# A graph network on one core: table sums on VectorE and normalising on ScalarE, two banks for the spread rates, and an earlier start of the filter

## The chip, the cores and the metric

The kernel runs on one core of a Trainium2 chip. The metric is the device time of one execution in microseconds, the median of several executions. The engines named below are TensorE (PE; its weight loads are a row of their own, PEld), VectorE (DVE), ScalarE (ACT), GpSimd (POOL) and SyncE (SP). SP and POOL issue the transfers; the indirect ones, with an index for each row, are POOL's.

## The reference

There are 12,500 nodes and 212,500 edges, 128 features, float32. `src` and `dst` are the ends of an edge.

```python
h = jnp.maximum(_layernorm(x), 0.0)
f = (softplus(edge_attr @ W1 + b1) - log(2)) @ W2 + b2           # one row an edge
x = x + segment_sum(h[dst] * f, src, N)
h = jnp.maximum(_layernorm(x), 0.0)

def conv(h, basis, comp, root, bias):                            # twice, relu between
    W = einsum('rb,bio->rio', comp, basis)                       # 8 relations, 4 bases
    seg = dst * 8 + edge_type
    agg = segment_sum(h[src], seg, N * 8)
    cnt = segment_sum(1, seg, N * 8)
    mean = agg / max(cnt, 1)
    return einsum('nri,rio->no', mean, W) + h @ root + bias

x = x + conv(relu(conv(h, ...)), ...)
```

## The kernel before

The nodes lie in 98 blocks of 128 (49 pairs), the edges in 416 groups of 512 (four columns of 128), 1661 columns in all. Each engine has its own stream of instructions, written out in one function for each stage and engine, and semaphores order them; there is no scheduler. The stages follow each other:

- `prepare` normalises the first blocks, sorts, and loads the weights. SP also loads the edge features of groups 0 and 1 into `so.edges`.
- `filter_layer`. In its first part, `plain()`, 252 groups are taken in order. A software pipeline of one step for each group: SP loads `edges`, the row numbers `low` and the window rows `win`; PE turns the edges and multiplies them with W1 and W2; ACT and DVE make the softplus and the place of each message; POOL scatters four columns to `msg_dram` (L1593). In the first 200 steps SP also issues `clear`, a transfer of 128 KB of zeros to one of the four accumulators `acc_dram`. At step 1 DVE runs `same_partition` (L1383 to L1391), which marks over all 1008 columns which of the previous columns of a group hold the same block. In the second part, `adding()`, POOL scatter-adds 163 groups into `acc_dram` (L1608), and the messages of the first part are summed in units (`unit`).
- `make_table`, below called the table stage, makes `h`, the normalised and rectified node table. For each pair of blocks SP loads three of the accumulators and POOL the fourth (`loaded`, the tile `made`; four buffers). PE adds them to `xs` in a bank: five products with the identity for each block, one for `xs` and four for the accumulators. ACT copies the bank back to `xs`; DVE takes statistics (`bn_stats`, `bn_aggr`); ACT makes the reciprocal deviation with Ln and Exp for two blocks at a time; DVE subtracts and multiplies; ACT rectifies; POOL stores the pair. DVE clears the ring of sums of the convolution (`hacc`) and makes the relation weights `wrel` beside it. Two banks are used in turn.
- `convolve`, twice (`which` 0 and 1). POOL gathers the columns (L2108), PE sums each against one-hot rows (L2120), DVE adds the sum into a ring (L2217). When a group closes a block, the block is finished: `turn_rows` transposes its own rows, `spread_rates` spreads 1/count over the partitions in two halves of 512 columns by a product (L2147), DVE weighs each half (`weigh`, L2232), PE mixes (`mix`: root L2135, bias L2136, eight relations L2139), and the result is stored or added to `xs`. In the first convolution (`COUNTED`) the counts go out and back by transfers of SP (`fetch_counts`, `keep_rates`), and a block's work lies `LATER` = 2 groups behind; in the second `LATER` = 0. The last three closings are in groups 410, 415 and 416, so two blocks are left when the gathers end.

The order of PE's block work in a convolution is this loop:

```python
for group in range(NG + 8):
    if group < NG:
        sum_columns(group)
    for t in closing_at(group - LATER):
        spread_rates(t, 1)
    for t in closing_at(group + 1 - LATER):
        turn_rows(t)
        spread_rates(t, 0)
    for t in closing_at(group - LATER - 1):
        mix(t)
```

## Time and profile before

| | |
|---|---|
| runs | 6958.81, 6961.69, 6962.61 us; median 6961.69 |
| the profiled execution | 6960.78 us, of which its span 6959.0 |
| PE busy | 5444.0 us, 78% of the span |
| POOL busy | 5221.3 us, 75% |
| DVE busy | 4258.5 us, 61% |
| ACT busy | 1961.7 us, 28% |
| first scatter of the filter | 90.56 us from the span's start |
| table stage | 2604.4 to 2746.05 us |
| first convolution | 2746.05 to 4858.1 us |
| second convolution | 4858.1 us to the end |

The span is the time from the first to the last recorded instruction; the execution's own time is 1.8 us more. The busy shares are averages over stages that have different limits, so the stages are read apart.

### The profile page before, as it was taken

How to read it: one execution, taken by the hardware profiler on the slowest of the kernel's cores; microseconds unless marked ns; L12 is line 12 of the kernel's file. 1: busy time of each engine (PE TensorE's matmuls, PEld its weight loads, DVE VectorE, ACT ScalarE, POOL GpSimd, SP SyncE). 2: the span in 40 equal slices, each digit the busy share in tenths (PEclk: the TensorE clock that was granted, in tenths of full speed). 3: DMA queues.
4: the chain of work that ended last, by engine and by line, in shares of the span. 5: the costliest groups of instructions: out<-in, count | busy, mean ns of one | idle time of the engine just before them, and what ended most of it. 6: DMA issues, size and time to landing. Idle time of an engine off the chain costs nothing. (4 is left out here: it accounts for less than half of the span.)

```text
span 6959.0 us, 125297 instructions
## 1 busy us (share of the span) xinstructions
PE 5444.0 (78%) x31388; PEld 4230.5 (61%) x31388; DVE 4258.5 (61%) x13384; ACT 1961.7 (28%) x3891; POOL 5221.3 (75%) x5105
## 2 busy tenths in 40 slices
PE   5788888788888867888888888776777777777777
PEld 4666666677767757665656556554555555555555
DVE  7767777678888865565665666665444444444444
ACT  5666666544444434111111111111000000000000
POOL 4777777788888885777777777776777777777776
PEclk9999999999999988666666666777555555666666
DMA  6767676599999976222222222222222222222222
GB/s 182 183 182 185 182 184 161 151 190 189 191 190 189 191 142 205 59 60 60 60 60 60 60 60 60 61 60 51 58 59 59 59 60 59 59 59 59 59 60 53
DMA packets 816681, 750.03 MB, mean 108 GB/s; under 512 B 126421, under 2 KB 719249, under 8 KB 815637
## 3 DMA queue, kind: packets, MB, share of 16 engines
q1 hardware_dynamic: 578020, 401.11, 22.5%
q0 software_dynamic: 237296, 340.25, 21.8%
q8 instruction: 276, 4.52, 0.3%
q14 instruction: 459, 3.76, 0.2%
q10 hardware_dynamic: 630, 0.39, 0.0%
HBM read 574.58 MB, written 165.86 MB: 106 GB/s over the span
## 5 line engine op out<-in xcount | busy, mean ns | idle before, releaser
L2108 POOL DMA_INDIRECT got<-h_dram,etcol x3322 | 3141.9, 946 | 1050.4 <-issue 1006.8
L2217 DVE SCALAR_TENSOR_TENSOR hacc<-bank,hacc 128x256 f32 (+1 forms) x3322 | 1184.0, 356 | 1927.2 <-PE bank L2120 790.6
L2120 PE MATMUL bank<-share,got 128*128 128x128 f32 x4436 | 1096.6, 394 | 512.8 <-DMA got<-h_dram,etcol 442.3
L2120 PEld LDWEIGHTS bank<-share,got 128*128 128x128 f32 x4436 | 913.9, 278 | 958.7 <-DMA got<-h_dram,etcol 722.0
L1593 POOL DMA_INDIRECT msg_dram<-total,idx x1008 | 974.1, 966 | 332.1 <-issue 273.9
L1608 POOL DMA_INDIRECT acc_dram<-total,idx x653 | 1023.0, 1567 | 209.3 <-issue 194.4
L2147 PE MATMUL bank<-rcnt,chosen 7*128 7x512 f32 (+45 forms) x784 | 720.1, 1016 | 212.3 <-issue 186.2
L2173 ACT ACTIVATE hacc<-ones_f 128x2048 f32<-128x2048 f32 (+1 forms) x196 | 290.8, 1484 | 1931.8 <-DVE umade L2232 1931.8
L2120 PE MATMUL bank<-hot,got 128*128 128x128 f32 x2208 | 548.2, 394 | 248.9 <-DMA got<-h_dram,etcol 212.3
L2120 PEld LDWEIGHTS bank<-hot,got 128*128 128x128 f32 x2208 | 454.2, 278 | 470.6 <-DMA got<-h_dram,etcol 340.1
L2198 DVE TENSOR_SCALAR share<-iota_f,dstcol 128x128 f32<-128x128 f32 x2218 | 668.8, 302 | 18.6 <-PEq L1952 13.1
L2139 PE MATMUL bank<-wrel,umade 128*128 128x128 f32 x3136 | 672.0, 401 | 0.7 <-DVE umade L2232 0.7
L2139 PEld LDWEIGHTS bank<-wrel,umade 128*128 128x128 f32 x3136 | 621.4, 303 | 41.2 <-issue 35.9
L2169 ACT ACTIVATE flat<-bank 128x128 f32<-128x128 f32 x196 | 54.4, 278 | 1571.9 <-PE bank L2129 1556.3
L1107 PEld LDWEIGHTS bank<-w,soft 128*128 128x128 f32 x3328 | 465.8, 202 | 45.9 <-issue 29.1
L1107 PE MATMUL bank<-w,soft 128*128 128x128 f32 x3328 | 467.7, 286 | 0.0
L1353 DVE SCALAR_TENSOR_TENSOR soft<-bank,neg_b,log1p 128x512 f32<-128x512 f32 x416 | 311.5, 749 | 223.6 <-ACT log1p L1229 222.0
L1098 PE MATMUL bank<-edges_t,w 128*128 128x512 f32 x830 | 430.2, 600 | 2.9 <-DVE soft L1353 2.9
L1123 PE MATMUL bank<-win,to_edge 128*128 128x128 bf16 x4992 | 367.6, 226 | 40.0 <-DVE total L1357 36.2
L1123 PEld LDWEIGHTS bank<-win,to_edge 128*128 128x128 bf16 x4992 | 327.8, 102 | 60.0 <-DVE total L1357 47.0
L2147 PEld LDWEIGHTS bank<-rcnt,chosen 7*128 7x128 f32 (+45 forms) x784 | 181.0, 285 | 296.1 <-issue 294.2
L1175 PEld LDWEIGHTS bank<-msg,same 128*128 128x128 f32 x1312 | 166.8, 198 | 310.8 <-issue 309.4
(263 smaller groups left out, 8117.3 us busy)
## 6 DMA issues: line engine op xcount, KB each, us to landing
edges<-in_edge_attr SPq DMA_DIRECT2D x415, 256.0 KB
unit<-msg_dram SPq DMA_DIRECT2D x616, 129.0 KB
got<-h_dram,etcol POOLq DMA_INDIRECT x3322
low<-rows_dram SPq DMA_DIRECT2D x164, 256.0 KB
win<-split_dram SPq DMA_DIRECT2D x416, 96.0 KB
low<-rows_dram SPq DMA_DIRECT2D x252, 128.0 KB
acc_dram<-zeros SPq DMA_DIRECT2D x200, 128.0 KB
made<-acc_dram SPq DMA_DIRECT2D x147, 128.0 KB, 3.3
```

The source lines that it names most:

```text
L1098: nc.tensor.matmul(bank_z[s.slot(2, 1) if two_banks else 0][:, :], g.w1[:, :], edges_t[s.slot(2, 1)][:, :], start=True, stop=True).then_in ...
L1107: ins = nc.tensor.matmul(bank_e[:, j * F:(j + 1) * F], soft[k][:, j * P:(j + 1) * P], g.w2[:, :], start=False, stop=True, skip_group_check ...
L1123: ins = nc.tensor.matmul(bank[:, j * F:(j + 1) * F], to_edge[k][:, j, :], win[s.slot(NE, 2)][:, part * F:(part + 1) * F], start=windows.ow ...
L1353: v.scalar_tensor_tensor(soft[k][:, :], bank_z[k if two_banks else 0][:, :], g.neg_b1[:, 0:1], log1p[k][:, :], ALU.max, ALU.add).then_inc( ...
L1593: pool.indirect_dma_start(g.msg_dram[:, :], bass.IndirectOffsetOnAxis(ap=idx[k][:, j:j + 1], axis=0), total[k][:, j, :], None).then_inc(s_ ...
L1608: pool.indirect_dma_start(g.acc_dram[j][:, :], bass.IndirectOffsetOnAxis(ap=idx[k][:, j:j + 1], axis=0), total[k][:, j, 0:F], None, comput ...
L2108: pool.indirect_dma_start(got[k][:, j, :], None, g.h_dram[which][:, :], bass.IndirectOffsetOnAxis(ap=source[:, c:c + 1], axis=0)).then_inc ...
L2120: ins = nc.tensor.matmul(columns[j][:, 0:P], got[k][:, j, :], equal, start=True, stop=True)
L2139: ins = nc.tensor.matmul(to, weighted[t % 2][:, r * P:(r + 1) * P], g.wrel[which][:, r * F:(r + 1) * F], start=False, stop=r == R - 1)
L2147: nc.tensor.matmul(bank_s, chosen[t % 2][0:t + 1, :], rates_all[0:t + 1, half * HALF:(half + 1) * HALF], start=True, stop=True).then_inc(s ...
L2198: v.tensor_scalar(hot[group % NHOT][:, j, :], g.iota_f[:, :], g.dstcol[:, c:c + 1], None, ALU.is_equal).then_inc(s_node, 1)
L2217: v.scalar_tensor_tensor(to, columns[j].rearrange("p (a n) -> p a n", n=NARROW), 1.0, to, ALU.mult, ALU.add).then_inc(s_sum, 1)
```

## The change

It has three parts, which do not touch each other.

1. *Start of the filter.* `FETCHED` = 4 buffers of edge features are loaded in the preparation, after the root and bias weights. The 200 clears start at step 6 (`CLEAR_FROM`). `same_partition` takes a range of columns: at step 1 it does the first 16 groups (64 columns), and at steps 4 to 8 one of its five parts each for the other columns.
2. *Table stage.* PE sums only the four accumulators. DVE adds the bank to `xs`, and no longer subtracts and multiplies, nor clears the ring. In place of this it makes a shift (minus mean times reciprocal deviation) for a pair. ACT no longer copies the bank; it clears the ring (Copy with scale 0) and rectifies with scale and shift in one instruction from `xs`. The lags of the pipeline grow: Ln and Exp of pair q at step 2q+3, the shift at 2q+5, ReLU at 2q+6, and there are eight buffers for the rectified rows.
3. *Convolution.* Each half of the spread rates has a bank of its own (6 and 7), and the turned rows lie in the upper part of banks 4 and 5. Both halves are spread one after the other, the mix comes a group earlier, and so do store and adding. SP fetches the counts of the closing block ahead of the storing of the previous group's rates, with one semaphore for even and one for odd blocks.

```diff
+FETCHED = 4
+FIRST_RANGE = 16
+CLEAR_FROM = 6
...
+            for k in range(2, FETCHED):
+                sp.dma_start(so.edges[k][:, :, :], edge_attr[k * GE:(k + 1) * GE, :].rearrange("(j p) f -> p j f", j=TG)).then_inc(so.s_edges[k], 16)
...
-                if isinstance(s.i, int) and s.c < 2:
+                if isinstance(s.i, int) and s.c < FETCHED:
...
-                    if s.c < TG * g.NCLEAR:
-                        clear(s.c // TG, s.c % TG)
+                    if CLEAR_FROM <= s.c < TG * g.NCLEAR + CLEAR_FROM:
+                        clear((s.c - CLEAR_FROM) // TG, (s.c - CLEAR_FROM) % TG)
...
                     if s.c == 1:
-                        same_partition(chain)
+                        mark_pairs(chain)
+                        for part in range(2 * TG - 3):
+                            same_partition(chain, 0, FIRST_RANGE * TG, part)
+                    if 4 <= s.c < 4 + 2 * TG - 3:
+                        same_partition(chain, FIRST_RANGE * TG, g.NTA, s.c - 4)
...
-                nc.tensor.matmul(bank, g.ident[:, :], g.xs[:, b, :], start=True, stop=False)
                 for j in range(TG):
-                    ins = nc.tensor.matmul(bank, g.ident[:, :], loaded[q % 4][:, j, b % 2, :], start=False, stop=j == TG - 1)
+                    ins = nc.tensor.matmul(bank, g.ident[:, :], loaded[q % 4][:, j, b % 2, :], start=j == 0, stop=j == TG - 1)
...
-            for s in range(NBLK + 2):
-                if s >= 2 and s % 2 == 0:
-                    q = (s - 2) // 2
+            for s in range(NBLK + 6):
+                if s >= 3 and s % 2 and s - 3 < NBLK:
+                    q = (s - 3) // 2
                     act.wait_ge(s_var, 2 * q + 2)
...
                 if s < NBLK:
-                    act.wait_ge(s_added, s + 1)
-                    nc.scalar.activation(g.xs[:, s, :], g.bank[s % 2][:, 0:F], ACT.Copy).then_inc(s_x, 1)
-                if s >= 3 and s % 2:
-                    q = (s - 3) // 2
-                    need(act, s_out[q % 4], q // 4 * 16)
+                    nc.scalar.activation(ring[:, s * P:(s + 1) * P], g.ones_f[:, :], ACT.Copy, scale=0.0)
+                if s >= 6 and s % 2 == 0 and s - 6 < NBLK:
+                    q = (s - 6) // 2
+                    need(act, s_out[q % 4], (q - 4) // 4 * 16)
+                    act.wait_ge(s_shift, q + 1)
+                    act.wait_ge(s_rstd, q + 1)
                     for b in range(2):
-                        act.wait_ge(s_shift, 2 * q + b + 1)
-                        nc.scalar.activation(rectified[q % 4][:, b, :], normed[q % 4][:, b, :], ACT.Relu).then_inc(s_h, 1)
+                        nc.scalar.activation(rectified[q % KEPT][:, b, :], g.xs[:, 2 * q + b, :], ACT.Relu, bias=shifts[q % 2][:, b, 0:1],
+                                             scale=scales[q % 2][:, b, 0:1]).then_inc(s_h, 1)
...
+                    dve.wait_ge(s_added, s + 1)
+                    v.tensor_tensor(g.xs[:, s, :], g.xs[:, s, :], g.bank[s % 2][:, 0:F], ALU.add).then_inc(s_x, 1)
...
+                if s >= 5 and s % 2 and s - 5 < NBLK:
+                    q = (s - 5) // 2
+                    dve.wait_ge(s_rstd, q + 1)
+                    need(dve, s_h, 2 * (q - 1))
+                    v.scalar_tensor_tensor(shifts[q % 2][:, :, :], norms[q % 2][:, :, 0:1], -1.0, scales[q % 2][:, :, :],
+                                           ALU.mult, ALU.mult).then_inc(s_shift, 1)
+                if 0 <= s - 2 < NBLK:
+                    b, q = s - 2, (s - 2) // 2
+                    dve.wait_ge(s_bn, b + 1)
...
                     v.bn_aggr(norms[q % 2][:, b % 2, :], moments[b % 2][:, :]).then_inc(s_var, 1)
...
                     for t in closing_at(group):
                         fetch_counts(t)
+                    for t in closing_at(group - 1):
                         keep_rates(t)
-                for t in closing_at(group - LATER - 2):
+                for t in closing_at(group - LATER - 1):
                     store(t)
...
                 for t in closing_at(group - LATER):
-                    spread_rates(t, 1)
+                    mix(t)
                 for t in closing_at(group + 1 - LATER):
                     turn_rows(t)
-                    spread_rates(t, 0)
-                for t in closing_at(group - LATER - 1):
-                    mix(t)
+                    for half in range(HALVES):
+                        spread_rates(t, half)
...
-                if j == 0:
-                    for t in closing_at(group - LATER - 1):
-                        weigh(t, 1)
+                if j < HALVES:
                     for t in closing_at(group - LATER):
-                        weigh(t, 0)
+                        weigh(t, j)
```

SP at the start of the filter, before: `low` are row numbers, `acc_dram<-zeros` a clear, `edges` edge features (here of group 2) and `win` the window rows.

```order
L974 DMA low<-rows_dram 128x512
L991 DMA acc_dram<-zeros 128x256
L974 DMA low<-rows_dram 128x512
L991 DMA acc_dram<-zeros 128x256
L969 DMA edges<-in_edge_attr 128x4x128
L974 DMA low<-rows_dram 128x512
L987 TENSOR_LOAD base
L987 ISA x2
L988 ISA
L988 DMA win<-split_dram 128x384
L991 DMA acc_dram<-zeros 128x256
L969 DMA edges<-in_edge_attr 128x4x128
```

The same place in the changed kernel, up to the first load of edge features, which is now that of group 4.

```order
L979 DMA low<-rows_dram 128x512 x3
L992 TENSOR_LOAD base
L992 ISA x2
L993 ISA
L993 DMA win<-split_dram 128x384
L979 DMA low<-rows_dram 128x512
L992 TENSOR_LOAD base
L992 ISA x2
L993 ISA
L993 DMA win<-split_dram 128x384
L974 DMA edges<-in_edge_attr 128x4x128
```

Two clears stood ahead of the first load of edge features and one behind the first window load; now the window rows of groups 0 and 1 are loaded first, and no clear stands there.

DVE in the middle of the table stage, before, somewhat more than a pair of blocks; `tmoments`, `tnorms` and `tscales` are the statistics, `hacc` is the ring that is cleared, `wrel` a relation weight, `sums` the normalised rows.

```order
L1769 BN_STATS tmoments_0<-xs 128x6
L1770 MEMSET hacc 128x128
L363 SCALAR_TENSOR_TENSOR wrel<-basis_sb_0,comp_sb_0,wrel 128x128
L1781 BN_AGGR tnorms_0<-tmoments_0 128x2
L1787 TENSOR_SCALAR sums_0<-xs,tnorms_0,tscales_0 128x128 x2
L1769 BN_STATS tmoments_0<-xs 128x6
L1770 MEMSET hacc 128x128
L363 SCALAR_TENSOR_TENSOR wrel<-basis_sb_0,comp_sb_0,wrel 128x128
L1781 BN_AGGR tnorms_0<-tmoments_0 128x2
```

The same in the changed kernel; `tshifts` is the shift of a pair.

```order
L1787 TENSOR_TENSOR xs<-xs,bank 128x128
L366 SCALAR_TENSOR_TENSOR wrel<-basis_sb_0,comp_sb_0,wrel 128x128
L1799 BN_STATS tmoments_0<-xs 128x6
L1811 BN_AGGR tnorms_0<-tmoments_0 128x2
L1787 TENSOR_TENSOR xs<-xs,bank 128x128
L366 SCALAR_TENSOR_TENSOR wrel<-basis_sb_0,comp_sb_0,wrel 128x128
L1799 BN_STATS tmoments_0<-xs 128x6
L1804 SCALAR_TENSOR_TENSOR tshifts_0<-tnorms_0,tscales_0 128x2
L1811 BN_AGGR tnorms_0<-tmoments_0 128x2
```

The sum into `xs` stands at the head of each block's work, and the aggregation comes two blocks behind it; the shift stands ahead of the second block's aggregation of the next pair.

PE behind the last column sum of the first convolution, before, for the last two blocks: the transpose of a block's own rows (`fetched`), the two halves of the spread rates (`rcnt`), then root, bias and relations.

```order
L2123 MATMUL bank<-share_0,ones 128x128
L2129 MATMUL bank<-ident,fetched_0 128x128
L2147 MATMUL bank<-rcnt,chosen_0 128x512 x2
L2129 MATMUL bank<-ident,fetched_0 128x128
L2147 MATMUL bank<-rcnt,chosen_0 128x512 x2
L2135 MATMUL bank<-wroot,flat_0 128x128
L2136 MATMUL bank<-biasb,ones_f 128x128
L2139 MATMUL bank<-wrel,umade_0 128x128 x8
```

The changed kernel at that place, for the first of the two blocks.

```order
L2148 MATMUL bank<-share_0,ones 128x128
L2155 MATMUL bank<-ident,fetched_0 128x128
L2173 MATMUL bank<-rcnt,chosen_0 128x512 x2
L2161 MATMUL bank<-wroot,flat_0 128x128
L2162 MATMUL bank<-biasb,ones_f 128x128
L2165 MATMUL bank<-wrel,umade_0 128x128 x8
```

The mix of the last block but one stood behind the spread rates of both blocks, and now follows its own.

## Rows read from the trace of the kernel before

**Rows 1.** Windows by stage: bounds, length, busy us (count) of PE, PEld, DVE, ACT, POOL, PEclk, DMA, GB/s.

```profile
90.50:1372.10 1281.60, 1044.78 (x8839) 837.17 (x8838) 907.61 (x2046) 845.50 (x1718) 974.14 (x1008) 0.96 0.68 178
...
1381.30:2604.40 1223.10, 1003.37 (x8109) 853.17 (x8107) 954.59 (x3297) 570.32 (x1125) 1022.97 (x653) 0.97 0.90 183
2604.40:2746.00 141.60, 120.50 (x980) 115.34 (x980) 83.61 (x460) 74.08 (x297) 70.67 (x98) 0.95 0.79 239
2746.00:4823.10 2077.10, 1670.29 (x7368) 1224.58 (x7368) 1249.93 (x3731) 265.12 (x385) 1571.14 (x1661) 0.68 0.23 60
4823.10:4858.10 35.00, 20.32 (x65) 13.03 (x65) 8.40 (x18) 6.04 (x10) 0.00 (x0) 0.64 0.06 13
...
6934.80:6959.00 24.20, 16.82 (x60) 11.35 (x60) 5.17 (x13) 2.67 (x4) 0.00 (x0) 0.70 0.05 10
```

**Rows 2.** Grouped rows: gathers of both convolutions; count, busy us, mean ns, idle before.

```profile
L2108 POOL DMA_INDIRECT got<-h_dram,etcol x3322 | 3141.9, 946 | 1050.4 <-issue 1006.8 <-PE bank L2123 30.8 <-PE bank L2120 12.8
```

**Rows 3.** Timeline at the filter's start: start us, duration, engine, idle before and its releaser.

```profile
78.99 0.43 SPq L969 DMA_DIRECT2D edges<-in_edge_attr  x1
...
81.92 0.68 DVE L1391 TENSOR_TENSOR within<-within,unit 128x1005 bf16<-128x1005 bf16 x1
...
82.86 1.12 PE L1090 MATMUL bank<-ident,edges 128*128 128x128 f32 x4 [4.58 <-DMA edges<-in_edge_attr]
...
90.56 1.20 POOL L1593 DMA_INDIRECT msg_dram<-total,idx  x1 [24.73 <-DVE total L1357]
...
96.13 0.96 POOL L1593 DMA_INDIRECT msg_dram<-total,idx  x1 [0.59 <-DVE total L1357]
```

**Rows 4.** Windows, 20 us in the middle of the table stage.

```profile
2660.00:2680.00 20.00, 19.84 (x165) 18.71 (x164) 13.82 (x80) 11.70 (x49) 11.58 (x17) 1.00 0.90 270
```

**Rows 5.** Groups of the table stage, 2640 to 2720: count, busy us, mean ns, idle.

```profile
L1769 DVE BATCH_NORM_STATS2 tmoments<-xs 128x6 f32<-128x128 f32 x64 | 18.6, 290 | 25.0 <-ACT xs L1749 25.0
...
L1749 ACT ACTIVATE xs<-bank 128x128 f32<-128x128 f32 x65 | 17.4, 268 | 6.2 <-PE bank L1734 5.5
...
L1781 DVE BATCH_NORM_AGGREGATE tnorms<-tmoments 128x2 f32<-128x6 f32 x64 | 11.2, 174 | 0.0
L363 DVE SCALAR_TENSOR_TENSOR wrel<-basis_sb,comp_sb,wrel 128x128 f32<-128x128 f32 x48 | 10.9, 228 | 0.0
...
L1744 ACT ACTIVATE tscales<-tnorms,eps 128x2 f32<-128x2 f32 x33 | 9.8, 296 | 6.1 <-DVE tnorms L1781 5.6
L1746 ACT ACTIVATE tscales<-tscales 128x2 f32<-128x2 f32 x33 | 6.7, 203 | 1.0
```

**Rows 6.** Groups of the whole run: a sum from a bank, and an ACTIVATE.

```profile
L1482 DVE TENSOR_TENSOR xs<-xs,bank 128x128 f32 x616 | 176.5, 287 | 125.0 <-DVE xs L1482 75.6 <-issue 39.0
...
L1244 ACT ACTIVATE unit<-xs,shift,rstd 128x128 f32<-128x128 f32 x90 | 37.6, 482 | 0.0
```

**Rows 7.** Timeline of the table stage: first matmul, two waits of a pair, last matmul.

```profile
2611.28 0.80 PE L1732 MATMUL bank<-xs,ident 128*128 128x128 f32 x2 [32.00 <-DMA made<-acc_dram]
...
2669.96 0.30 ACT L1744 ACTIVATE tscales<-tnorms,eps 128x2 f32<-128x2 f32 x1 [0.26 <-DVE tnorms L1781]
...
2670.69 0.29 DVE L1769 BATCH_NORM_STATS2 tmoments<-xs 128x6 f32<-128x128 f32 x1 [0.77 <-ACT xs L1749]
...
2737.81 1.06 PE L1734 MATMUL bank<-made,ident 128*128 128x128 f32 x8
```

**Rows 8.** Timeline of PE in the first convolution's tail.

```profile
4832.95 2.04 PE L2147 MATMUL bank<-rcnt,chosen 97*128 97x512 f32 x2 [6.39 <-issue]
4835.87 2.04 PE L2147 MATMUL bank<-rcnt,chosen 97*128 97x512 f32 x2 [0.88 <-DVE umade L2232]
...
4849.69 3.78 PE L2139 MATMUL bank<-wrel,umade 128*128 128x128 f32 x16
```

**Rows 9.** Timeline of PE in the second convolution's tail.

```profile
6946.24 2.04 PE L2147 MATMUL bank<-rcnt,chosen 98*128 98x512 f32 x2 [0.88 <-DVE umade L2232]
...
6953.51 2.05 PE L2139 MATMUL bank<-wrel,umade 128*128 128x128 f32 x16
```

More of the change, by code:

```diff
@@ L153, in __init__ @@
         self.NLS = self.NLATE * CHUNK_STEPS
-        assert 2 * CHUNK_STEPS <= self.NLS <= self.NA - 6 and TG * self.NCLEAR <= self.NA
+        assert 2 * CHUNK_STEPS <= self.NLS <= self.NA - 6 and TG * self.NCLEAR + CLEAR_FROM <= self.NA
         self.NSET = self.NG - self.NA - UNIT_LAG
@@ L255, in __init__ @@
         self.fix_row = sb("fix_row", [P, P], I32)
-        self.edges = [sb(f"edges{k}", [P, TG, F]) for k in range(2)]
+        self.edges = [sb(f"edges{k}", [P, TG, F]) for k in range(FETCHED)]
         self.edges_t = [sb(f"edges_t{k}", [F, GE]) for k in range(2)]
@@ L876, in sem @@
             return nc.alloc_semaphore(name)
-        edges = [*so.edges, *(sb(f"edges{k}", [P, TG, F]) for k in range(2, NE))]
+        edges = so.edges
         rows = [sb(f"rows{k}", [2, GE], BF16) for k in range(NE)]
@@ L1387, in same_partition @@
                 chain(v.memset(so.within[:, 0:TG], 0.0))
-                chain(v.tensor_tensor(so.within[:, 1:], code[:, 1:], code[:, 0:g.NTA - 1], ALU.is_equal))
-                for k in range(2, TG):
-                    chain(v.tensor_tensor(equal[:, k:], code[:, k:], code[:, 0:g.NTA - k], ALU.is_equal))
-                    chain(v.tensor_tensor(so.within[:, k:], so.within[:, k:], equal[:, k:], ALU.add))
+            def same_partition(chain, first, last, part):
+                if part == 0:
+                    a = max(first, 1)
+                    chain(v.tensor_tensor(so.within[:, a:last], code[:, a:last], code[:, a - 1:last - 1], ALU.is_equal))
+                else:
+                    lag = 2 + (part - 1) // 2
+                    a = max(first, lag)
+                    if part % 2:
+                        chain(v.tensor_tensor(equal[:, a:last], code[:, a:last], code[:, a - lag:last - lag], ALU.is_equal))
+                    else:
+                        chain(v.tensor_tensor(so.within[:, a:last], so.within[:, a:last], equal[:, a:last], ALU.add))
             def residues(chain):
@@ L1679, in make_table @@
         loaded = [made[k][:, :].rearrange("p (j b f) -> p j b f", j=TG, f=F) for k in range(4)]
-        normed = [sums[k][:, 0:2, :] for k in range(4)]
-        rectified = [sums[k][:, 2:4, :] for k in range(4)]
+        rectified = [sums[k % 4][:, k // 4 * 2:k // 4 * 2 + 2, :] for k in range(8)]
+        KEPT, STORE_LAG = len(rectified), 6
         moments = [sb(f"tmoments{k}", [P, 6]) for k in range(2)]
@@ L1684, in make_table @@
         scales = [sb(f"tscales{k}", [P, 2, 1]) for k in range(2)]
+        shifts = [sb(f"tshifts{k}", [P, 2, 1]) for k in range(2)]
+        ring = hacc[:, :, :].rearrange("p b f -> p (b f)")
         low_b = seg
@@ L1716, in own_gpsimd @@
                 pool.dma_start(loaded[q % 4][:, 3, :, :], pair_rows(g.acc_dram[3], q)).then_inc(s_sums2[q % 4], 16)
-                if q >= 4:
-                    store(q - 4)
-            for q in range(PAIRS - 4, PAIRS):
+                if q >= STORE_LAG:
+                    store(q - STORE_LAG)
+            for q in range(PAIRS - STORE_LAG, PAIRS):
                 store(q)
@@ new lines, in own_vector @@
+                    dve.wait_ge(s_added, s + 1)
+                    v.tensor_tensor(g.xs[:, s, :], g.xs[:, s, :], g.bank[s % 2][:, 0:F], ALU.add).then_inc(s_x, 1)
+                n = s - 16
+                if 0 <= n < TERMS:
+                    if n == 0:
+                        dve.wait_ge(g.s_weights, 16 * 8)
+                    if n >= R:
+                        dve.wait_ge(s_chain, n - R + 1)
+                    relation_term(nc, g.wrel, basis_sb, comp_sb, n).then_inc(s_chain, 1)
+                if 0 <= s - 1 < NBLK:
+                    b = s - 1
+                    dve.wait_ge(s_x, b + 1)
+                    need(dve, s_var, b - 1)
+                    v.bn_stats(moments[b % 2][:, :], g.xs[:, b, :]).then_inc(s_bn, 1)
@@ L2035, in convolve @@
         mixed = [g.bank[4 + k][:, 0:F] for k in range(2)]
-        bank_f, bank_s = g.bank[6][:, 0:P], g.bank[7][:, :]
+        bank_s = [g.bank[6 + k][:, :] for k in range(HALVES)]
+        turned = [g.bank[4 + k][:, P:2 * P] for k in range(2)]
         source = g.etcol[:, :].bitcast(I32)
@@ L2128, in turn_rows @@
                 need(pe, s_flat, done_before + t)
-                nc.tensor.transpose(bank_f, fetched[t % 2][:, :], g.ident[:, :]).then_inc(s_turned, 1)
+                need(pe, s_h if which == 0 else s_nodes, t - 1)
+                nc.tensor.transpose(turned[t % 2], fetched[t % 2][:, :], g.ident[:, :]).then_inc(s_turned, 1)
             def mix(t):
@@ L2145, in spread_rates @@
                 pe.wait_ge(s_saved[t % 2], (t // 2 + 1) * 16)
-                need(pe, s_idle, (done_before + t) * HALVES + half)
-                nc.tensor.matmul(bank_s, chosen[t % 2][0:t + 1, :], rates_all[0:t + 1, half * HALF:(half + 1) * HALF],
+                need(pe, s_idle, (done_before + t - 1) * HALVES + half + 1)
+                nc.tensor.matmul(bank_s[half], chosen[t % 2][0:t + 1, :], rates_all[0:t + 1, half * HALF:(half + 1) * HALF],
                                  start=True, stop=True).then_inc(s_spread, 1)
@@ L2231, in weigh @@
                 need(dve, s_mixed, done_before + t - 1)
-                v.tensor_tensor(halves(weighted[t % 2])[half], bank_s.rearrange("p (r n) -> p r n", n=P), ring[:, part(half), slot_of(t)],
+                v.tensor_tensor(halves(weighted[t % 2])[half], bank_s[half].rearrange("p (r n) -> p r n", n=P), ring[:, part(half), slot_of(t)],
                                 ALU.mult).then_inc(s_idle, 1)
```

56 lines of the change are left out of this document (18 added, 38 removed).

## The prediction

> **What bounds the kernel now.** I read the windows by stage first, then the grouped rows of the engine that is busy in each, then the timeline at the places between the stages. The page calls POOL (GpSimd) and TensorE (PE) about equally busy over the span, but the windows [rows 1] part the run into long stretches with one owner. In the plain part of the filter POOL scatters 1008 columns in 1281.6 us, 1.271 us a column and 5.09 a group of four. In the second part 653 scatter-adds take 1223.1 us. Each convolution has 1661 gathers; the first takes 2077.1 us, 1.251 each. The grouped row of the gathers [rows 2] says what stands between two of them: 946 ns of work, and idle time that is almost wholly "issue", so POOL waits for nobody. Such a stretch is as long as its number of indirect transfers, and nothing that another engine saves in it can show. The second convolution's gathers, as many, fill the time from 4858.1 to 6934.8. The change adds and drops no gather and no scatter. So the four stretches, some 6660 of 6959.0 us, are fixed, and only four places can move: the start before the first scatter, the table stage (141.6 us), the tail of the first convolution (35.0) and that of the second (24.2) [rows 1].
>
> **The start.** POOL's first scatter begins at 90.56, and the second group's at 96.13, both released by VectorE's (DVE's) product [rows 3]. In front of them TensorE waits 4.58 us, up to 82.86, for the edge features of the third group. SyncE issues that load only at 78.99 [rows 3], behind two row loads and two clears, as the order of SP shows. At the same time VectorE is busy with five whole-width comparisons of 0.68 us, the last of which ends at 81.92 + 0.68 = 82.60 [rows 3]. Both covers end within 0.3 us of each other, so removing one alone would give 0.3 us; the change removes both. The features of groups 2 and 3 are loaded in the preparation, and at step 1 VectorE compares 64 columns instead of 1008. By width a short comparison is 0.68 x 64/1007 = 0.04 us, but a fixed part must be expected: with 0.1 us each, five take 0.5 us where five took 3.4. TensorE and VectorE then start this group about 4.5 us earlier. What is late next is POOL: its first scatter comes at about 86.2, and from there its pace holds. I take **4.4 us**. Below it, 3, if the first product waits for the window rows, whose load also moves up but less; above it 6, if TensorE, without its idle time, keeps the upper clock.
>
> The removed work comes back: the other 944 columns, one comparison of about 0.64 us in each of steps 4 to 8. VectorE is busy 907.6 us over 252 groups, 3.6 a group, against POOL's 5.09 [rows 1], so 0.64 fits, and POOL covers it. Without that cover it would be 5 x 0.64 = 3.2 us. The 200 clears come six steps later; they are finished at step 205 of 252, and what needs them is the second part of the filter. They cost nothing.
>
> **The table stage.** The window 2660 to 2680 [rows 4] has 165 TensorE records; a pair of blocks has 20, so it is 8.25 pairs, 2.42 us each. TensorE is busy for 19.84 of the 20 us, and the DMA engines for 0.90 at 270 GB/s. A pair moves five pieces of 131,072 bytes (four loads, one store), 655,360 bytes: 2.43 us at 270 GB/s, the same pace. Who sets it? Not the transfers alone, since 270/0.90 = 300 GB/s would be 2.18 us. VectorE waits 0.77 us for ScalarE's copy of the bank, and ScalarE's logarithm 0.26 for VectorE's statistics [rows 7]: the block's own chain TensorE, copy, statistics, logarithm, copy runs in a loop over two banks, and TensorE waits in little pieces inside it.
>
> After the change, per pair:
> - TensorE: 16 records for 20. With the busy time of the window, 19.84/8.25 x 16/20 = 1.92 us.
> - VectorE loses two normalisings and two clearings and gets two sums (287 ns, the same shape and bank read in the filter [rows 6]) and a shift on 128x2, which I price as the 174 ns of the aggregation [rows 5]. 2 x (287 + 228 + 290 + 174) + 174 = 2132 ns if nothing overlaps.
> - ScalarE: logarithm 296, exponential 203, two clearings as its copies (268) [rows 5], two ReLU with scale and bias from a register of each partition. The filter has such an instruction of the same size at 482 ns [rows 6]. 296 + 203 + 536 + 964 = 1999 ns, and with a hop of 0.26 about 2.3.
> - DMA: unchanged, 2.18 at the rate of 300 GB/s.
>
> The longer lags take the engines out of the loop, so the pace becomes the largest of these: between 2.18 and 2.35. I take 2.25, nearer to the transfers. The first matmul is at 2611.28, as now [rows 7]. Then 48 x 2.25 = 108.0, the last pair 1.8, and what else moves: 141.6 us at 239 GB/s [rows 1] are 33.8 MB, 49 pairs are 32.1, and of the 1.7 left (the low table, the weights) about 1.4 MB fall between the first and the last matmul, 4.7 us. So the last matmul would end at 2725.8, where it now ends at 2737.81 + 1.06 = 2738.87 [rows 7]: 13.1 earlier. Behind it the chain gets two ReLU of 482 ns in place of short ones and one more hop: minus 0.7. **12.4 us**; with 2.18 it is 15.8, with 2.35 7.6, with 2.43 (the loop stays) 3.7.
>
> The Trainium skill ("DMA: Bandwidth & Descriptors", Specifications) gives 358 GB/s as the memory's limit for one core; an estimate by it is 1.83 us a pair, under which TensorE's 1.92 would be the pace and the gain some 28 us in place of 12.4. The trace's 300 is what I use.
>
> **The first convolution's tail.** The last two blocks run serially: from 4832.95 to 4849.69 + 3.78 = 4853.47, 20.5 us [rows 8]. There is one bank for the spread rates, so a half of 2.04 us waits for VectorE to weigh the half before (0.88 us [rows 8]), three times at 0.66 to 0.88, 2.4 us. With two banks both halves run back to back, and the mix's root and bias products cover the weighing. A block then takes 2 x 2.04 + 4.9 = 9.0 us, two blocks with one turn 0.4 make 18.4, less 0.5 of overlap 17.9, against 20.5. With the store behind it one group earlier I take **3.0**. From below 1.8, if one wait of 0.88 stays in each block; from above 6, if TensorE without its pauses gets its upper clock: 16 mixing products take 3.78 us here and 2.05 in the last block of the second convolution [rows 8, 9].
>
> **The second tail** has the same waits between halves, 0.88 [rows 9], once in each of the last two blocks: **1.6**, between 0 (the adding and storing of the last block ends it anyway) and 4.3 (at the upper clock). Inside the convolutions nothing is gained: the mix comes a group earlier, but POOL's pace covers it.
>
> **Sum**: 4.4 + 12.4 + 3.0 + 1.6 = 21.4. The profiled execution took 6960.78 (span 6959.0), so 6939.4; it lies 0.9 under the median 6961.69, which changes nothing: **6939.5**. A change below 0.2% (13.9 us) can't be told from none here.
>
> **Rivals.**
> ScalarE becomes the bound. It gets the ReLU with two operands and the clearing, and a pair of 2.3 or more with every hop. Against it: back-to-back rows of ScalarE overlap, and its lags are long. At 2.35 the table stage gives 7.6 and the total 16.6: 6944. The Trainium skill ("ScalarE: Activation LUTs", Rules for kernel authors) says that ReLU, sums and products belong on VectorE and not on ScalarE; it speaks against this part, though here VectorE has 2.1 of its own.
>
> The transfers keep today's pace. For it: 0.90 is already near full, and the pace by bytes and by pairs is the same number. Then the stage gives 3.7 and the total 12.7: 6948, inside 0.2%.
>
> The start doesn't move, because another load (low rows or window rows) is as late as the features were. For it: there are three row loads and a window load ahead. Against it: they are small, and the clears between them go too. Total 17.0: 6944.
>
> Slower: VectorE and ScalarE fall into lockstep in the table stage. The shift waits on VectorE for the exponential, and behind it stand the next aggregation and the sum that frees TensorE's bank. If the shift waited for a logarithm that itself waits for that aggregation, a pair would cost 2.13 + 0.50 + two hops of 0.26 [rows 5, 7], 3.15 us: the last matmul at 2611.28 + 151.2 + 6.5 = 2769, 30 us later; with the other terms 22 slower, 6982. It decides from 2.70 us a pair (no gain in all) and from 2.99 (slower by 0.2%). Against it: the shift of a pair stands two blocks behind its last aggregation, some 1.9 us of VectorE's work, and the logarithm and exponential with two hops are 1.0.
>
> **How the numbers follow.** Chances: gain of 16 to 27 as worked out, with ScalarE or the still start at its lower end, 0.55; more (transfers at 2.18 and the upper clock in the tails, up to 32) 0.10; 8 to 16 (the table stage's pace stays, or two small terms fail) 0.22; nothing to speak of 0.08; slower by lockstep 0.05. The part of the third above 13.9 is about 0.09, so faster is 0.75, the same 0.20, slower 0.05. Range 6930 to 6952: gains of 9 to 31, about 0.82.
>
> **What would show it.** The first scatter near 86.2 with no wait of TensorE for edge features; the window of the table stage at about 129 us, with a pair each 2.25 and the DMA share near 0.97; the tails at about 32 and 22.6; all POOL stretches unchanged to 1 us. The prediction is wrong if TensorE's or VectorE's waits in the table stage name a ScalarE tile with a pair of 2.4 or more, if POOL shows a stall of over 0.4 us in the first ten groups, or if the spread of a block waits for the counts' transfers, whose order on SP the change turns round.

## The result: 1.0% slower, where 0.3% faster was forecast

The changed kernel takes 7026.93 us (median of 7 runs, 7019.77 to 7052.18), the kernel before 6960.25 (8 runs): ratio 1.0100, 95% interval 1.0088 to 1.0112. The forecast was 6939.5, range 6930 to 6952. The profiled execution has a span of 7032.6 us against 6959.0.

### The profile page after: what moved, and what is told of

The parts are those of the page before. It is cut to its first block and busy times, and to the rows that moved or that the text cites. A ratio compares the mean times of both kernels' runs of the same rounds, so it can differ in the third digit from the quotient of the medians.

```text
span 7032.6 us, 124873 instructions
## 1 busy us (share of the span) xinstructions
PE 5413.8 (77%) x31192; PEld 4181.5 (59%) x31192; DVE 4247.0 (60%) x13340; ACT 1971.5 (28%) x3891; POOL 5220.4 (74%) x5105
## 3 DMA queue, kind: packets, MB, share of 16 engines
q1 hardware_dynamic: 578020, 401.11, 22.1%
## 5 line engine op out<-in xcount | busy, mean ns | idle before, releaser
L2145 PEld LDWEIGHTS bank<-share,got 128*128 128x128 f32 x4436 | 876.0, 266 | 920.3 <-DMA got<-h_dram,etcol 496.0
L2145 PEld LDWEIGHTS bank<-hot,got 128*128 128x128 f32 x2208 | 435.1, 265 | 451.3 <-DMA got<-h_dram,etcol 229.6
L2165 PE MATMUL bank<-wrel,umade 128*128 128x128 f32 x3136 | 652.3, 392 | 17.6 <-DVE umade L2257 16.7
L2165 PEld LDWEIGHTS bank<-wrel,umade 128*128 128x128 f32 x3136 | 603.1, 295 | 59.2 <-DVE umade L2257 41.4
L2173 PEld LDWEIGHTS bank<-rcnt,chosen 7*128 7x128 f32 (+45 forms) x784 | 228.2, 321 | 451.1 <-issue 451.1
```

Of the source, the lines that this page charges most:

```text
L2145: ins = nc.tensor.matmul(columns[j][:, 0:P], got[k][:, j, :], equal, start=True, stop=True)
L2165: ins = nc.tensor.matmul(to, weighted[t % 2][:, r * P:(r + 1) * P], g.wrel[which][:, r * F:(r + 1) * F], start=False, stop=r == R - 1)
L2173: nc.tensor.matmul(bank_s[half], chosen[t % 2][0:t + 1, :], rates_all[0:t + 1, half * HALF:(half + 1) * HALF], start=True, stop=True).then ...
```

## The profile after

The windows by stage of the changed kernel, to be held against [rows 1] (bounds, length, busy us of PE, PEld, DVE, ACT, POOL, PEclk, DMA, GB/s):

```profile
88.20:1370.00 1281.80, 1032.34 (x8839) 827.25 (x8837) 910.20 (x2050) 844.11 (x1717) 974.67 (x1008) 0.97 0.68 178
1378.90:2601.60 1222.70, 1005.14 (x8104) 856.18 (x8100) 953.58 (x3297) 570.16 (x1125) 1023.71 (x653) 0.96 0.90 183
2601.60:2729.40 127.80, 100.08 (x784) 95.64 (x784) 80.10 (x413) 85.23 (x297) 70.66 (x99) 0.90 0.85 265
2729.40:4887.00 2157.60, 1700.41 (x7268) 1202.71 (x7268) 1228.38 (x3685) 260.30 (x381) 1570.01 (x1661) 0.66 0.23 58
4887.00:4938.90 51.90, 34.07 (x166) 24.45 (x166) 23.15 (x63) 10.59 (x15) 0.04 (x1) 0.77 0.05 12
4938.90:7014.50 2075.60, 1493.78 (x5712) 1135.95 (x5712) 979.29 (x3633) 156.13 (x288) 1569.69 (x1661) 0.63 0.23 59
7014.50:7032.60 18.10, 13.36 (x60) 9.52 (x60) 4.98 (x13) 2.55 (x4) 0.03 (x1) 0.82 0.07 13
```

From the bounds, the span's difference of 73.6 us is made up so (the stretches between plain part and adding included in the first line):

| stretch | before | after | difference | forecast |
|---|---|---|---|---|
| up to the end of the scatter-adds | 2604.4 | 2601.6 | -2.7 | -4.4 |
| table stage, to the first gather | 141.7 | 127.8 | -13.9 | -12.4 |
| gathers of the first convolution | 2077.1 | 2157.6 | +80.5 | 0 |
| its transition | 35.0 | 51.9 | +16.9 | -3.0 |
| gathers of the second | 2076.7 | 2075.6 | -1.0 | 0 |
| last tail | 24.2 | 18.1 | -6.1 | -1.6 |

The table stage and the last tail gave more than forecast, the start less. The loss is in the first convolution alone, most of it in a stretch that the prediction called fixed. The grouped row of the gathers [rows 2] now reads:

```profile
L2133 POOL DMA_INDIRECT got<-h_dram,etcol x3322 | 3139.8, 945 | 1148.9 <-issue 999.1 <-PE bank L2148 129.7 <-PE bank L2145 20.1
```

Idle time released by TensorE has risen from 43.6 to 149.8 us: GpSimd waits for TensorE to free a gather buffer. There are 8 such buffers, each for a group of four columns, 40 us of gathers. Matching each gather's end with the end of its column's count product in the trace gives how far TensorE is behind. Before, the median is 9.4 us over columns 400 to 800 and 12.2 over 800 to 1200. After the change it climbs from 5 to 37 us over the first 110 groups, and from there the buffers are full: 70 pauses of 0.5 to 2.7 us between gathers, 80.6 us above the usual 0.3 between two gathers.

TensorE's groups between 3300 and 4750 us show where the room went (count, busy us, mean ns, idle before and releasers). Before:

```profile
L2120 PE MATMUL bank<-share,got 128*128 128x128 f32 x1552 | 418.9, 394 | 101.5 <-DMA got<-h_dram,etcol 55.3 <-DVE hacc L2217 42.0 <-DVE share L2198 3.3
L2147 PE MATMUL bank<-rcnt,chosen 25*128 25x512 f32 (+54 forms) x272 | 247.9, 1009 | 130.1 <-issue 127.6 <-DVE umade L2232 2.4
L2120 PE MATMUL bank<-hot,got 128*128 128x128 f32 x776 | 211.2, 394 | 54.5 <-DMA got<-h_dram,etcol 28.7 <-DVE hacc L2217 25.4
...
L2139 PE MATMUL bank<-wrel,umade 128*128 128x128 f32 x1088 | 208.8, 370 | 0.7 <-DVE umade L2232 0.7
```

After:

```profile
L2145 PE MATMUL bank<-share,got 128*128 128x128 f32 x1462 | 388.2, 376 | 106.8 <-DVE hacc L2242 105.5
L2173 PE MATMUL bank<-rcnt,chosen 25*128 25x512 f32 (+51 forms) x256 | 240.0, 1090 | 134.9 <-issue 134.9
L2165 PE MATMUL bank<-wrel,umade 128*128 128x128 f32 x1038 | 217.2, 394 | 0.0
L2145 PE MATMUL bank<-hot,got 128*128 128x128 f32 x736 | 197.2, 377 | 61.4 <-DVE hacc L2242 61.0
```

A TensorE that has room waits for gathered columns, so the idle time put down to `got` is its reserve. Before it was 55.3 + 28.7 = 84 us in 1450, 1.2 us for each block of 21.2. After the change none is left; in its place TensorE waits 166 us for VectorE to take sums out of the banks (67 before). Both kernels idle some 130 us ahead of the spread rates. The profile names no releaser for this wait (`issue`); by the code it is for the counts that go out and back, and it is gone in a run below that asks for them a group later. One block in the changed kernel (start us, duration, idle before):

```profile
3310.11 0.46 PE L2145 MATMUL bank<-share,got 128*128 128x128 f32 x2 [0.34 <-DVE hacc L2242]
...
3314.97 0.76 PE L2145 MATMUL bank<-hot,got 128*128 128x128 f32 x2
...
3315.64 0.41 PE L2155 MATMUL bank<-ident,fetched 128*128 128x128 f32 x1
...
3318.11 3.75 PE L2173 MATMUL bank<-rcnt,chosen 25*128 25x512 f32 x4 [2.06 <-issue]
...
3322.83 0.43 DVE L2242 SCALAR_TENSOR_TENSOR hacc<-bank,hacc 128x256 f32 x1 [3.92 <-PE bank L2148]
...
3325.80 3.78 PE L2165 MATMUL bank<-wrel,umade 128*128 128x128 f32 x16
...
3330.25 0.42 DVE L2242 SCALAR_TENSOR_TENSOR hacc<-bank,hacc 128x256 f32 x1 [3.83 <-PE bank L2148]
...
3331.93 0.94 POOL L2133 DMA_INDIRECT got<-h_dram,etcol  x1 [2.36 <-PE bank L2148]
```

TensorE turns the rows, stands still for 2.06 us, and then runs at the lower of its two clock levels, 1.2 and not 2.4 GHz: both halves 3.75, four sums, the mix 3.78. It was at the lower level before the pause already: the sum at 3314.97 takes 0.76 us, the one at 3310.11 has 0.46. VectorE has nothing to do for 3.92 and 3.83 us meanwhile, since the four banks of sums let it have four columns in hand at most, and GpSimd then stands for 2.36 us.

## The experiments

Theory A at the start: the work of a block now comes in two long pieces, and their length decides. Theories W and D came after the first four runs. Times are medians in us, each beside the kernel before on the same chip; the lag is the median over columns 400 to 800, the stall is GpSimd's idle time above the usual between the first convolution's gathers.

| run | time | before | ratio, 95% | stall | lag |
|---|---|---|---|---|---|
| no_conv | 6944.83 | 6965.40 | 0.9959 to 0.9982 | 0 | 9.3 |
| conv_only | 7044.18 | 6965.40 | 1.0102 to 1.0136 | 52.1 | 35.3 |
| split_halves | 6931.73 | 6965.40 | 0.9935 to 0.9968 | 0 | 14.3 |
| mix_later | 6930.36 | 6965.40 | 0.9934 to 0.9967 | 0 | 6.1 |
| later3 | 6930.57 | 6960.87 | 0.9936 to 0.9969 | 0 | 6.8 |
| kept_busy | 6931.09 | 6960.87 | 0.9938 to 0.9971 | 0 | 5.8 |
| spread_twice | 7068.33 | 6960.87 | 1.0136 to 1.0170 | 94.8 | 38.6 |
| interleaved | 6929.44 | 6960.87 | 0.9934 to 0.9967 | 0 | 9.4 |
| before_busy | 6967.36 | 6966.07 | 0.9991 to 1.0010 | 0 | 5.2 |
| busy_to_the_end | 6929.47 | 6966.07 | 0.9932 to 0.9965 | 0 | 5.8 |

**no_conv** has the first two parts of the change, **conv_only** the third.

> Start and table stage changed, convolutions as before. Theory A (the loss lies in the first convolution alone, where TensorE's work for a block now comes in two long pieces): no stall of GpSimd's gathers, 0.2 to 5 us gained at the start, 14 in the table stage, so 14 to 20 us under the kernel before (about 6943). Rival (the table stage or the start leaves TensorE or the transfers in a worse state for the convolution): gathers stall as in the changed kernel, 70 to 100 us above this.

> The kernel before with the convolution's part alone. Theory A: the gathers of the first convolution stall for about 80 us, its transition grows by about 17, the last tail shrinks by about 6, so some 90 us slower than the kernel before (about 7050). Rival (the parts act together): less than 40 slower.

Both came near to what theory A had: 21 us gained without the third part, 79 lost with it alone, 52 of them as stall where 80 were expected. The loss is the convolution's own, and nothing of the table stage is needed for it.

**split_halves**: two banks, but TensorE's order of before, with the weighing, storing and adding that belong to it.

```diff
                 for t in closing_at(group - LATER):
-                    mix(t)
+                    spread_rates(t, 1)
                 for t in closing_at(group + 1 - LATER):
                     turn_rows(t)
-                    for half in range(HALVES):
-                        spread_rates(t, half)
+                    spread_rates(t, 0)
+                for t in closing_at(group - LATER - 1):
+                    mix(t)
```

> All of the change with its two banks, but TensorE's order of before: the second half of the spread rates after the next group's sums, the mix a group later again. Theory A (the length of the pieces decides): no or nearly no stall, first convolution's gathers within 5 us of 2077, total about 6940 to 6950. Rival B (the new order of SyncE's transfers of counts and rates, or the banks themselves): stalls of 50 us or more stay, total over 7000.

6931.73: neither the banks nor SyncE's new order cost anything, only where the pieces stand.

**mix_later**: both halves together, only the mix a group later, and with it the storing and adding.

```diff
-                for t in closing_at(group - LATER):
-                    mix(t)
...
+                for t in closing_at(group - LATER - 1):
+                    mix(t)
```

> All of the change, but the mix a group later again; both halves still back to back. Theory A: the pieces are as long as in the changed kernel (wait for the rates and two halves; mix), so VectorE still idles in them and the stalls stay: over 60 us of stall, total within 25 us of the changed kernel. Rival C (the block's whole work lies too close together: with one group of sums between spread and mix, TensorE falls behind): the extra group between them takes the stalls away, total 6940 to 6960.

6930.36: **theory A fell**. The pieces are no shorter, and the loss is gone; rival C had it. One group of sums more between the halves and the mix is enough. In the same window as above TensorE's reserve is 160.2 + 65.3 us, the idle time ahead of the spread rates 75, and the mix's mean 347 ns, where it was 394:

```profile
L2145 PE MATMUL bank<-share,got 128*128 128x128 f32 x1537 | 421.7, 404 | 168.3 <-DMA got<-h_dram,etcol 160.2 <-DVE hacc L2242 7.3
L2173 PE MATMUL bank<-rcnt,chosen 26*128 26x512 f32 (+54 forms) x272 | 231.6, 1000 | 74.9 <-issue 74.8
...
L2145 PE MATMUL bank<-hot,got 128*128 128x128 f32 x776 | 210.1, 399 | 74.5 <-DMA got<-h_dram,etcol 65.3 <-DVE hacc L2242 8.7
L2165 PE MATMUL bank<-wrel,umade 128*128 128x128 f32 x1099 | 193.4, 347 | 0.0
```

What an extra group does can be two things: VectorE has sums in hand when the mix begins (theory D), or the mix lies farther behind the pause and finds the clock risen (theory W). The next runs were made to part the two.

**later3**: `LATER = 3` in the first convolution, so the rates are there when they are asked for.

> All of the change, but in the first convolution a block is finished three groups behind its closing and not two. Theory W (TensorE, once late, stands 2.1 us in every block waiting for the rates, and the block's work behind that pause runs at the lower clock): the wait goes to nearly 0, no stall, total 6925 to 6940. Theory D (VectorE idles while TensorE does a long piece, and the sums come back only at VectorE's pace): the piece is shorter by 2 of 6.2 us, so part of the stalls stays, 20 to 50 us, total 6960 to 6990.

6930.57, as theory W had it, and theory D not. The spread rates wait for nothing in the window (row 2), and what had been lost there stands as a wait for gathers. But the clock has not risen with it: a record of the spread still takes 1035 ns, where the changed kernel has 1090:

```profile
L2145 PE MATMUL bank<-share,got 128*128 128x128 f32 x1544 | 413.2, 391 | 188.0 <-DMA got<-h_dram,etcol 136.6 <-DVE hacc L2242 38.1 <-DVE share L2223 6.8
L2173 PE MATMUL bank<-rcnt,chosen 25*128 25x512 f32 (+54 forms) x273 | 241.5, 1035 | 0.0
```

**kept_busy**: the order of the changed kernel, with work put into the pause.

```diff
                     turn_rows(t)
+                    if COUNTED:
+                        need(pe, s_idle, (done_before + t - 1) * HALVES + 1)
+                        for again in range(6):
+                            nc.tensor.matmul(bank_s[0][:, 0:P], g.ident[:, :], g.ident[:, :], start=True, stop=True)
                     for half in range(HALVES):
                         spread_rates(t, half)
```

> All of the change; between a block's transpose and its spread rates TensorE does six products of the identity with itself into the bank that the first half then overwrites, so it does not stand still while the rates are on their way. Theory W, its clock part: the granted clock rises, the mix runs in 2.05 and not 3.78 us more often, stalls under 20 us, total 6930 to 6950 although work was added. Theory D: the piece is as long as before or longer by up to 1 us, stalls of 80 us or more, total over 7020.

6931.09, 96 us under the changed kernel, although some 2.4 us of products were added for each of 98 blocks (166.0 us for the 68 blocks of the window). Groups in the window, and one block:

```profile
L2145 PE MATMUL bank<-share,got 128*128 128x128 f32 x1545 | 361.2, 360 | 243.7 <-DMA got<-h_dram,etcol 233.5 <-DVE hot L2227 6.4 <-DVE hacc L2246 3.4
...
L2145 PE MATMUL bank<-hot,got 128*128 128x128 f32 x773 | 179.6, 359 | 119.4 <-DMA got<-h_dram,etcol 113.5 <-DVE share L2227 3.1 <-DVE hacc L2246 2.7
L2186 PE MATMUL bank<-ident 128*128 128x128 f32 x816 | 166.0, 384 | 0.0
L2165 PE MATMUL bank<-wrel,umade 128*128 128x128 f32 x1088 | 139.5, 282 | 60.1 <-DVE umade L2261 60.1
L2173 PE MATMUL bank<-rcnt,chosen 26*128 26x512 f32 (+54 forms) x272 | 137.1, 626 | 0.6 <-issue 0.6
```

```profile
3711.81 0.42 PE L2155 MATMUL bank<-ident,fetched 128*128 128x128 f32 x1
3712.02 2.65 PE L2186 MATMUL bank<-ident 128*128 128x128 f32 x12
3714.60 1.98 PE L2173 MATMUL bank<-rcnt,chosen 45*128 45x512 f32 x4
```

The transpose, the six products and both halves follow one another without a pause. A record of the spread takes 626 ns in the mean, where it took 1090, one of the mix 282 for 394, and the granted clock of 3300 to 4100 is 0.82 for 0.65. The reserve is 347 us. Both pieces of the block's work are shorter at this clock, so VectorE's time without work shrinks with them: the run shows that filling the pause undoes the loss, but not which of the two theories names what had made it.

**spread_twice** and **before_busy** put the same question to the kernel before: about as much extra work for a block, once behind the pause (the first half computed twice), once in it (the six products).

> The kernel before, with the first half of each block's spread rates computed twice in the first convolution: about 1 to 1.9 us more of TensorE for each of 98 blocks, nothing else. If TensorE had no room there already before the change (a block's work and 17 sums fill the 21.2 us that GpSimd takes for 17 gathers): it falls behind, uses up the 8 gather buffers and stalls GpSimd, 40 to 150 us slower. If its busy share of 80% means room: within 15 us of the kernel before.

> The kernel before, with six products of the identity for each block of the first convolution placed in the wait for the rates, about as much added work as the doubled half, which stood behind that wait and cost 108 us. Theory W (the pause drops TensorE's clock for the work behind it): nothing is lost, TensorE's lag behind the gathers falls from 9 to 12 us to about 6, total within 8 us of the kernel before. Rival (any work added to TensorE there is paid): 50 us or more slower.

The first costs 107 us, the second nothing that can be told (ratio 0.9991 to 1.0010). GpSimd's gathers in the two:

```profile
L2108 POOL DMA_INDIRECT got<-h_dram,etcol x3322 | 3140.5, 945 | 1154.2 <-issue 1005.0 <-PE bank L2123 134.8 <-PE bank L2120 14.3
```

```profile
L2108 POOL DMA_INDIRECT got<-h_dram,etcol x3322 | 3144.9, 947 | 1050.0 <-issue 1018.0 <-PE bank L2123 18.3 <-PE bank L2120 13.7
```

So the kernel before had hardly any room in this stage, and work behind the pause is paid there in stalls like the changed kernel's, without any part of the change.

**interleaved**: the halves after the second and fourth sum of a group, two relations of the mix after each sum of the next.

> All of the change, but in the first convolution the block's work is cut up: half of the spread rates after the second and fourth sum of the second group behind the closing, two relations of the mix after each sum of the third. Theory D and theory W both: no piece over 2.1 us, VectorE always has sums in hand and the rates are there when asked for, so no stall, TensorE's lag at the end of the gathers under 8 us, total 6920 to 6935, the best of all. If neither holds and it is the two banks or SyncE's order: over 7000.

6929.44, as expected, but by less room than expected: a lag of 9.4 us, and the records of the spread and the mix take 1121 and 407 ns. The clock is as low as in the changed kernel, yet VectorE idles least of all (4.9 us a block, 7.3 in the changed kernel, by its waits of over 0.6 us). The pause is nearly gone too, 14 us in the window, so the run does not part theory D from theory W. It does show that a mix at the lower clock in every block is not enough for a loss.

**busy_to_the_end**: kept_busy, with 22 products in place of six ahead of the last block but one, and none ahead of the last.

> As the run that keeps TensorE busy, but with 22 such products ahead of the last block but one, where the wait for the rates is 6.5 us, and none ahead of the last. By the clock: that block's halves and mix run at the upper level, 3 to 4 us off the transition of 29, total about 6927. If the transition is set by the transfers of the counts and rates alone: no difference, 6930.

In the profile the transition falls from 29.5 us (kept_busy) to 23.6, since that block's spread and mix run at the upper clock, 1.95 and 2.05:

```profile
4807.61 5.08 PE L2186 MATMUL bank<-ident 128*128 128x128 f32 x44
4814.41 1.95 PE L2173 MATMUL bank<-rcnt,chosen 97*128 97x512 f32 x4 [1.72 <-issue]
...
4817.14 2.05 PE L2165 MATMUL bank<-wrel,umade 128*128 128x128 f32 x16
```

The median, 6929.47, is 1.6 under kept_busy's on another chip, with ranges that overlap: unclear as a time. Six kernels lie within 2.3 us of each other, 0.46 to 0.52% under the kernel before, and beat both it and the changed one; which is best can't be told.

## Why the prediction was wrong

**The step that failed** is the first: "Such a stretch is as long as its number of indirect transfers, and nothing that another engine saves in it can show", and its use, "the mix comes a group earlier, but POOL's pace covers it". It took the absence of stalls for room. The stall-free row of the gathers [rows 2] shows only that the 8 buffers never filled. The room is in TensorE's waits for gathered columns, 84 us in 1450, and in the lag, a median of 12 us and 19 at most. Both stand in the trace of the kernel before, and the prediction rests on neither. Of rivals the prediction had none in this place: its slower case, lockstep of VectorE and ScalarE in the table stage, didn't occur. One of its signs of being wrong, that the spread waits for the counts' transfers, did occur, 2.1 us a block; but the kernel before has 1.9, and split_halves keeps SyncE's new order of them without a loss.

**What happened in its place.** All that TensorE does for 17 columns and one block has to fit into the 21.2 us that GpSimd takes for them. The table gives it from the window 3300 to 4750 us of each trace, in us for 17 columns: the window's totals, divided by its count products and times 17. Of the idle time, up to 0.4, in kept_busy 1.0, has other causes, mostly the weighed halves.

| run | TensorE busy | wait for the rates | wait for VectorE's sums | wait for columns | in all | granted clock |
|---|---|---|---|---|---|---|
| before | 17.0 | 1.9 | 1.0 | 1.2 | 21.2 | 0.69 |
| no_conv | 17.2 | 2.0 | 1.0 | 0.9 | 21.2 | 0.68 |
| split_halves | 17.1 | 1.9 | 0.8 | 1.4 | 21.2 | 0.69 |
| the changed kernel | 17.7 | 2.1 | 2.6 | 0 | 22.4 | 0.66 |
| conv_only | 17.7 | 2.0 | 2.4 | 0 | 22.1 | 0.66 |
| spread_twice | 18.8 | 2.4 | 1.2 | 0 | 22.5 | 0.68 |
| mix_later | 16.7 | 1.1 | 0.2 | 3.3 | 21.3 | 0.69 |
| later3 | 16.9 | 0 | 0.9 | 3.0 | 21.2 | 0.67 |
| interleaved | 17.7 | 0.2 | 2.4 | 0.7 | 21.2 | 0.67 |
| kept_busy | 15.1 | 0 | 0.1 | 5.1 | 21.3 | 0.81 |

The three runs with a loss are those whose reserve, the wait for columns, is used up. From before to the changed kernel the other columns rise by 2.5 us, and 1.2 were there. Of the 2.5, the wait for VectorE's sums is 1.6, busy time 0.7, the wait for the rates 0.2; from no_conv to conv_only the rise is 1.9, with 1.4, 0.5 and nothing. In spread_twice the reserve is gone as well, but TensorE's order is that of before, and the wait for VectorE is 1.2: most of the 2.4 to 2.6 belongs to the new order, and not to being late. Before the change eight sums and the second half lay between the first half and the mix; now two long pieces have four sums between them, and in the block shown VectorE runs dry in each.

The clock's direct part, in the busy time, is smaller, and the mix's clock does not part the runs that lose from the others: in this window a record of the mix takes 379 ns in conv_only, which loses, and 384, 383 and 407 in no_conv, split_halves and interleaved, which don't. Nor does the pause alone make the clock low: in 51 of the window's 64 blocks of the changed kernel TensorE was at the lower level before the pause. The Trainium skill ("TensorE: Matmul & The Clock Gate", HAM oscillation) describes a kernel in which TensorE waits for a transfer between short pieces of work, and each next piece starts at the lower clock. The trace agrees in part: both halves of the spread take 3.75 us behind the pause and 1.98 in kept_busy, where it is filled, but in later3, without a pause, their records are nearly as slow as in the changed kernel.

What is shown: the stage had hardly any room (spread_twice); the loss comes from where TensorE's order puts the mix (mix_later, and split_halves with the old order whole); and it goes when the wait for the rates is taken out (later3, interleaved) or filled at a higher clock (kept_busy). Not shown is how much of the wait for VectorE would stay if only the clock were higher: no run changes one of the two alone. That VectorE runs dry because the pieces are long is read from the trace and was not tested by itself; theory D in the form put on record, stalls of 20 to 50 us in later3 and over 80 in kept_busy, fell.

**The other steps.** *Start*: TensorE's wait for edges is gone, and the first scatter came at 88.25, forecast 86.2. The filter's own chain gained 4.8, but 2.5 us were lost ahead of it, most of it where the preparation's counting products ran longer at the lower clock: 63 of them in 5.67 us where the kernel before has 4.35, and again 5.22 for 4.38. That is scatter from one execution to the next: over all profiles here the first scatter is at 87.3 in the mean of the eight with this part and at 91.8 in the four without, 4.5 apart for 4.4.

*Table stage*: 13.9 for 12.4, and 13.9 again between the means of the same profiles (130.0 and 143.9). Four windows of 20 us of the changed kernel (columns as above), and two of its groups there:

```profile
2640.00:2660.00 20.00, 17.64 (x147) 16.68 (x147) 15.37 (x81) 16.91 (x60) 13.53 (x19) 1.00 0.99 310
2660.00:2680.00 20.00, 19.39 (x164) 18.58 (x163) 16.96 (x91) 16.26 (x59) 14.04 (x21) 1.00 1.04 324
2680.00:2700.00 20.00, 18.26 (x152) 17.20 (x150) 16.51 (x86) 16.22 (x59) 14.11 (x20) 1.00 0.99 309
2700.00:2720.00 20.00, 18.96 (x158) 18.08 (x159) 12.73 (x72) 16.32 (x61) 12.24 (x17) 1.00 0.90 286
```

```profile
L1775 ACT ACTIVATE sums<-xs,tshifts,tscales 128x128 f32<-128x128 f32 x68 | 29.3, 478 | 0.0
...
L1787 DVE TENSOR_TENSOR xs<-xs,bank 128x128 f32<-128x128 f32 x67 | 19.3, 288 | 14.4 <-PE bank L1753 12.0
```

616 TensorE records in these 80 us (those on an edge are counted in two windows), 16 a pair, are a pair each 2.08, forecast 2.25. The engines moved 307 GB/s in the mean of the four windows, up to 324, where the prediction's estimate for full engines was 300; its other estimate, 1.83 us a pair, was not reached. So the loop was left and the pace lies near the transfers, as forecast, but that the sum came out is in part luck. At 2.08 it gives 106.3 us from the first product to the last, where it gave 114.5 at 2.25; measured are 112.1 (before 127.6), since the first eight pairs take 3.3 us each in the changed kernel and 3.4 before, which the sum lacks. For the same reason it shows a gain of 3.7 at today's pace, where nothing would change. And behind the last product the stage takes 8.9 us, where before it was 7.2 and 0.7 more were forecast. ScalarE, with its ReLU of 478 ns, is busy for 16.3 of 20 us, and VectorE's sums wait for TensorE's bank and not for it: that rival was out.

*First tail*: the waits between the halves are gone, but TensorE's lag of 28 us had to be worked off first. Without the lag the transition is 25.5 to 29.5 in the kernels above, 5.5 to 9.5 gained against 3.0, mostly beyond its bound of 6. *Second tail*: 6.1 for 1.6, beyond its bound of 4.3, because without the pauses both mixes and the last block's halves ran at the upper clock (2.05 us for the 16 records of a mix).

## What to carry to other kernels

An engine that fills a deep buffer shows no stall until its consumer's whole reserve is gone. Before calling a stage fixed, read the consumer's reserve, which is the time it waits for that producer, and compare every edit with it, waits included: here 1.2 us a block against 2.5. A short wait on TensorE costs its length in every block, 2 us here, so dependent work is best placed where its inputs are already there; where that can't be, products without use in the wait brought the upper clock to the work behind it (kept_busy). The rows also speak for putting long pieces where the engine that shares the banks still has work in hand; that was not tested by itself.

## What the runs showed of the hardware

Products without use in a pause of 2 us raised the granted clock between 3300 and 4750 us from 0.66 to 0.81, gave back 96 us in the changed kernel, and cost nothing that can be told in the one before; about as much work behind the pause cost that one 107. Without the pause and without the products (later3) the clock stayed at 0.67. The DMA engines reached 324 GB/s at a share of 1.04 in the table stage, 270 at 0.90 before [rows 4], so dividing a rate by its share did not give the ceiling.
